# Counts of edges widened on three engines instead of two, and a new order behind the sweep, in a four-layer graph network

### What does this kernel compute?

```python
edge_index = jnp.stack([src, dst])
h = jnp.maximum(_layernorm(x), 0.0);  x = x + _L0_gnn_ref(h, ...)
# messages relu([h[src], h[dst], ea] @ mW1 + mb1) @ mW2 + mb2, mean by target,
# update relu([h, agg] @ uW1 + ub1) @ uW2 + ub2 + h, layer norm
h = jnp.maximum(_layernorm(x), 0.0);  x = x + _L1_gnn_ref(h, ...)
# h @ W1 + b1 + segment_sum(h[src], dst) @ W2 + b2
h = jnp.maximum(_layernorm(x), 0.0);  x = x + _L2_gnn_ref(h, ...)
# segment_sum(norm * (h @ W)[src], dst) + bias, norm from edge weights and degrees
h = jnp.maximum(_layernorm(x), 0.0);  x = x + _L3_gnn_ref(h, ...)
# a = 0.9 * segment_sum(h[src] * norm, dst) + 0.1 * h;  h + relu(a)
```

### Which lines change?

GpSimd becomes a third widener: all groups below 8 in layer 1, all below 4 in layer 3, and each other group with i = 2. The others go to ScalarE (i = 0, 4) and VectorE (i = 1, 3) as before. Layer 1 is multiplied in the order 0, 1, 2, 3, 5, 6, 7, 4, 8, 9, ..., so that the group with the tiles of the last piece comes later; buffers and waits go by the place in this order. TensorE's queue gets three more edits: groups 5 to 9 of layer 1 move in front of and between the transposes; layer 2's chunk j waits for the reading of transposes 0 to j, not of all; in layer 3 the output transposes of chunk j-1 stand behind the first group of chunk j, not behind all five. In layer 2's last stage the normalisation follows its addition in the same step. Banks of PSUM for `make_T1` change, as bank 1 is in use by chunk 1.

```diff
+        ORDER = {1: [0, 1, 2, 3, 5, 6, 7, 4] + list(range(8, GROUPS_1)), 3: list(range(GROUPS_1))}
+        place = {s: {m: n for n, m in enumerate(ORDER[s])} for s in ORDER}
+        def widener(s, m):
+            if m < (8 if s == 1 else 4) or m % NG == 2:
+                return "POOL"
+            return "DVE" if m % NG % 2 else "ACT"
+        def all_multiplied(s, j):
+            return max(place[s][NG * j + i] for i in range(NG)) + 1
+        def widen(eng, s, m, copy):
+            j, i, n = m // NG, m % NG, place[s][m]
...
+            if n >= 4:
+                eng.wait_ge(s_den[s], n - 3)
...
+            to = wide[n % 4][:, :, 0:32 * c].rearrange("p h (u c) -> p h u c", c=32)
+            return copy(to, of)
...
             def wait_widened(s, j):
-                for i in (NG - 1, NG - 2):
+                for i in range(NG):
                     sp.wait_ge(*widened(s, NG * j + i))
...
-            for j, tiles in enumerate(TILES):
+            def widen_group(s, m):
+                widen(pool, s, m, pool.tensor_copy).then_inc(s_con, 1)
+            def lo_part(j):
                 pool.wait_ge(s_hi, NPC + j + 1)
                 pool.tensor_tensor(tiles_of(Hr[:, :, 1, :], j), tiles_of(g3, j), tiles_of(hi_read, j), ALU.subtract)\
                     .then_inc(s_lo, 1)
+            pool.wait_ge(s_oh, NQ)
+            pool.wait_ge(s_bop, STEPS)
+            widen_group(1, 0)
+            pool.wait_ge(s_pre, NQ)
+            widen_group(1, 1)
+            widen_group(1, 2)
+            for k in range(OUTS):
+                pool.wait_ge(s_cst[k], stored_blocks())
+            for m in (3, 5, 6, 7, 4):
+                widen_group(1, m)
+            for m in range(8, GROUPS_1):
+                if widener(1, m) == "POOL":
+                    widen_group(1, m)
+            for j in range(4):
+                lo_part(j)
+            pool.wait_ge(s_den[1], GROUPS_1)
+            widen_group(3, 0)
+            pool.wait_ge(s_den[2], 2 * NC - 3)
+            widen_group(3, 1)
+            pool.wait_ge(s_den[2], 2 * NC - 2)
+            widen_group(3, 2)
+            widen_group(3, 3)
+            for j in range(4, NC):
+                lo_part(j)
+            for m in range(4, GROUPS_1):
+                if widener(3, m) == "POOL":
+                    widen_group(3, m)
...
-            pipeline((0, first_of_3), (2, root(4, 0)), (3, scaled_rows(0)), (3, split_hi))
-            act.wait_ge(s_den[2], 2 * NC - 1)
-            widen_to(3, 4, 5)
+            pipeline((0, root(4, 0)), (0, scaled_rows(0)), (0, split_hi))
             for j in range(NC):
+                widen_group(3, NG * j + 4)
+                if j + 1 < NC:
+                    widen_group(3, NG * j + 5)
                 late_part(0, j)
-                widen_to(3, NG * (j + 1), NG * (j + 2))
                 dense_read(3)(j)
...
                 if r == 0:
                     last_piece()
+                    widen_chunk(1, 1)
                     factors_begin(0)
...
-                pipeline((0, first_of_3), (0, lambda j: add_sums(j) if r == 0 else None), (1, add_O2(r)),
-                         (2, norm(4, r, more=((DINV3, rs3, nb3), (SELF3, rs2, nb2)))))
+                pipeline((0, lambda j: add_sums(j) if r == 0 else None), (1, add_O2(r)),
+                         (1, norm(4, r, more=((DINV3, rs3, nb3), (SELF3, rs2, nb2)))))
...
             def layer3(r):
-                for j in range(NC):
+                if r == 0:
+                    widen_group(3, NG + 1)
+                for j in range(1, NC):
                     if r == 0:
-                        widen_chunk(3, j + 1)
+                        widen_group(3, NG * j + 3)
+                    finish(r, j - 1)
+                    if r == 0 and j + 1 < NC:
+                        widen_group(3, NG * j + NG + 1)
+                finish(r, NC - 1)
...
             for j in range(NC - 2):
                 make_T1(j)
-            dense_group(1, 4)
+            for m in (5, 6, 7, 4):
+                dense_group(1, m)
             for j in range(NC - 2, NC):
                 make_T1(j)
+            for m in (8, 9):
+                dense_group(1, m)
             pe.wait_ge(ev["T1"], NC)
-            pipeline((0, lambda j: dense(1, j) if j else None), (1, out1(s_acc[1])))
+            pipeline((0, lambda j: dense(1, j) if j > 1 else None), (1, out1(s_acc[1])))
...
-            pe.wait_ge(ev["T2"], NC)
-            pipeline((0, lambda j: dense2(j) if j else None), (1, out2))
+            for j in range(1, NC):
+                pe.wait_ge(ev["T2"], j + 1)
+                dense2(j)
+                out2(j - 1)
+            out2(NC - 1)
             dense(3, 0)
             pe.wait_ge(ev["O2"], NC)
-            pipeline((0, lambda j: dense(3, j) if j else None), (1, out3(s_acc[3])))
+            for j in range(1, NC):
+                dense_group(3, NG * j)
+                out3(s_acc[3])(j - 1)
+                for i in range(1, NG):
+                    dense_group(3, NG * j + i)
+            out3(s_acc[3])(NC - 1)
```

More of the change, by code:

```diff
@@ L172, in gnn_kernel @@
         degw = sb("degw", [128, 4, GROUPS, 4])
+        CON = 12
         RING = 3
@@ L683, in _ @@
                 store_out(1)
-        CON = 12
         NWT = 17
@@ L895, in hi_piece, with widen_group, widen_chunk @@
                 act.activation(Hr[:, ts, 0, :], h[:, ts, :], ACT.Copy).then_inc(s_hi, 1)
-            def widen(s, m):
-                j, i = m // NG, m % NG
-                c = chunk_steps(j)[1]
-                if s == 1 and j == 0:
-                    act.wait_ge(s_lst, 32)
-                else:
-                    act.wait_ge(*landed(s, j, 0))
-                if m >= 4:
-                    act.wait_ge(s_den[s], m - 3)
-                of = count_bufs[AT_C[s][j]][:, 0:c, GT * i:GT * i + GT, :].rearrange("p u h c -> p h u c")
-                to = wide[m % 4][:, :, 0:32 * c].rearrange("p h (u c) -> p h u c", c=32)
-                act.activation(to, of, ACT.Copy).then_inc(s_wa, 1)
+            def widen_group(s, m):
+                widen(act, s, m, lambda to, of: act.activation(to, of, ACT.Copy)).then_inc(s_wa, 1)
+            def widen_chunk(s, j):
+                for m in range(NG * j, min(NG * (j + 1), GROUPS_1)):
+                    if widener(s, m) == "ACT":
+                        widen_group(s, m)
             steps = ((2, root(1, 0, PIECES)), (3, rows(1, 0, h, ACT.Identity, h, PIECES)), (4, root(2, 0, PIECES)),
@@ L946, in _ @@
                 piece_steps(q)
-            act.wait_ge(s_oh, NQ)
-            act.wait_ge(s_bop, STEPS)
-            widen(1, 0)
-            act.wait_ge(s_pre, NQ)
-            widen(1, 2)
             def bias_rows(r):
@@ L984, in stage @@
                 def stage(j):
-                    read_sums(s, j, (s_den[s], min(2 * j + 2, 2 * NC - 1) if s == 2 else NG * (j + 1)))
+                    read_sums(s, j, (s_den[s], min(2 * j + 2, 2 * NC - 1) if s == 2 else all_multiplied(s, j)))
                 return stage
-            def widen_to(s, m0, m1):
-                for m in range(m0, min(m1, GROUPS_1)):
-                    if m % NG % 2 == 0:
-                        widen(s, m)
             def late_part(r, j):
@@ L1314, in lo_piece, with widen_group @@
                 dve.tensor_tensor(Hr[:, ts, 1, :], h[:, ts, :], hi_read[:, ts, :], ALU.subtract).then_inc(s_lo, 1)
-            def widen(s, m):
-                j, i = m // NG, m % NG
-                c = chunk_steps(j)[1]
-                if s == 1 and j == 0:
-                    dve.wait_ge(s_lst, 32)
-                else:
-                    dve.wait_ge(*landed(s, j, 0))
-                if m >= 4:
-                    dve.wait_ge(s_den[s], m - 3)
-                of = count_bufs[AT_C[s][j]][:, 0:c, GT * i:GT * i + GT, :].rearrange("p u h c -> p h u c")
-                to = wide[m % 4][:, :, 0:32 * c].rearrange("p h (u c) -> p h u c", c=32)
-                dve.tensor_copy(to, of).then_inc(s_wd, 1)
+            def widen_group(s, m):
+                widen(dve, s, m, dve.tensor_copy).then_inc(s_wd, 1)
             def widen_chunk(s, j):
-                if j < NC:
-                    for i in (1, 3):
-                        widen(s, NG * j + i)
+                for m in range(NG * j, min(NG * (j + 1), GROUPS_1)):
+                    if widener(s, m) == "DVE":
+                        widen_group(s, m)
             steps = ((2, variance_V), (3, norm(1, 0, parts=PIECES)), (4, residual_piece),
@@ L1347, in _ @@
             for q in range(NQ + 1):
-                if q == NQ:
-                    dve.wait_ge(s_pre, NQ)
-                    widen(1, 1)
                 if q >= 1:
@@ L1425, in last_piece @@
                 read_A_piece(g, bank(0, 128 * len(PIECES[g])))
-                for k in range(OUTS):
-                    dve.wait_ge(s_cst[k], stored_blocks())
-                widen(1, 3)
                 ready = [(q, late, stage, SLOT[q - late][1]) for q in range(NQ, max(SLOT) + 8) for late, stage in steps
```

(5 more changed lines are left out.)

52 lines of the change are left out of this document (24 added, 28 removed).

### What does the profiler show before the change?

The page is one execution under the profiler, slowest core; times in us unless marked ns, Lnnn a source line. Parts: engine busy times, 40 slices in busy tenths (PEclk is TensorE's granted clock), DMA queues, the critical chain, the costliest instruction groups (busy, mean ns, idle before and its releaser), DMA issues.

```text
span 1004.5 us, 20964 instructions
## 1 busy us (share of the span) xinstructions
PE 865.5 (86%) x7785; PEld 793.7 (79%) x7785; DVE 640.0 (64%) x1762; ACT 549.7 (55%) x1054; POOL 465.9 (46%) x456
## 2 busy tenths in 40 slices
PE   1518889887888988799999999969999999998986
PEld 1418878887888878799999999758888888876765
DVE  6345886968787887686899989657533111164362
ACT  2515666665665665567778788655550011149661
POOL 3277777777777777777777776000000000010000
PEclk9859999999999999899999999979999999999996
DMA  6833566667566655876666666630639677854100
GB/s 172 200 93 77 166 168 174 176 161 230 172 177 180 175 171 159 135 202 177 166 183 180 174 177 173 218 106 1 211 126 395 244 283 268 300 153 131 38 22 24
DMA packets 117411, 169.16 MB, mean 168 GB/s; under 512 B 17287, under 2 KB 83485, under 8 KB 117306
## 3 DMA queue, kind: packets, MB, share of 16 engines
q1 hardware_dynamic: 97674, 136.82, 42.8%
q0 software_dynamic: 13872, 28.32, 12.8%
q10 hardware_dynamic: 5760, 2.62, 1.1%
HBM read 109.26 MB, written 58.45 MB: 167 GB/s over the span
## 4 chain that ended last, share of the span: by engine, by line
PE 49%; POOL 28%; issue 9%; DMA 6%; DVE 5%; ACT 2%; SPq 1%; DVEq 0%; ACTq 0%
POOL room L722 27%; PE ps L1802 14%; PE ps L1817 13%; PE ps L1643 4%; PE ps L1677 4%; PE ps L1644 4%; PE ps L1657 3%; DMA edge_windows<-room 3%; DMA room<-p_rows,idx 3%; PE ps L1787 2%; DVE wide_room L1328 1%; PE ps L1675 1%; DVE hT L1510 1%; PE ps L1630 1%; DMA ST<-in_edge_weight 1%
## 5 line engine op out<-in xcount | busy, mean ns | idle before, releaser
L722 POOL DMA_INDIRECT room<-p_rows,idx x416 | 438.0, 1053 | 126.8 <-issue 123.4
L1643 PE MATMUL ps<-room,ident 128*128 128x128 f32 x832 | 174.9, 293 | 76.7 <-DMA room<-p_rows,idx 48.7
L1643 PEld LDWEIGHTS ps<-room,ident 128*128 128x128 f32 x832 | 131.3, 199 | 83.4 <-DMA room<-p_rows,idx 55.4
L1677 PE MATMUL ps<-room 128*128 128x100 bf16 x2400 | 170.0, 208 | 0.0
L1644 PE MATMUL ps<-room 128*128 128x128 f32 x832 | 166.5, 283 | 0.0
L835 ACT ACTIVATE g<-ps 128x512 f32<-128x512 f32 x104 | 62.2, 598 | 173.3 <-PE ps L1644 171.9
L1227 DVE TENSOR_TENSOR room<-room,Wp 128x800 bf16<-128x800 bf16 x300 | 155.2, 571 | 0.0
L1675 PE MATMUL ps<-room 128*128 128x100 bf16 x800 | 152.0, 208 | 0.0
L1677 PEld LDWEIGHTS ps<-room 128*128 128x128 bf16 x2400 | 148.3, 97 | 3.5
L1817 PE MATMUL ps<-room,h 128*128 128x256 f32 (+1 forms) x650 | 136.3, 371 | 1.7 <-DVE hT L1419 1.7
L1802 PE MATMUL ps<-wide_room,parts 128*128 128x512 f32 (+1 forms) x520 | 124.4, 396 | 13.8 <-DVE wide_room L1328 8.7
(11 more groups left out here) (189 smaller groups left out, 1207.4 us busy)
## 6 DMA issues: line engine op xcount, KB each, us to landing
weight_blocks<-room SPq DMA_DIRECT2D x100, 400.0 KB
room<-weight_blocks SPq DMA_DIRECT2D x12, 3200.0 KB
room<-dst_row SPq DMA_DIRECT2D x104, 128.0 KB
room<-count_blocks SPq DMA_DIRECT2D x8, 1600.0 KB
count_blocks<-room SPq DMA_DIRECT2D x100, 100.0 KB
room<-p_rows,idx POOLq DMA_INDIRECT x416
first_c<-count_blocks SPq DMA_DIRECT2D x4, 1600.0 KB
edge_windows<-room SPq DMA_DIRECT2D x1, 3328.0 KB
```

The costliest lines, as they stand in the source:

```text
L722: return pool.indirect_dma_start(to, None, table, bass.IndirectOffsetOnAxis(ap=at, axis=0))
L1643: pe.matmul(to, ident[:, :], G[:, n % GS, c, :], start=True, stop=False)
L1677: weighed = pe.matmul(bank(6 + hh)[:, at], lo, movw[:, k, a, i, :, t], start=a == 0, stop=a == PARTS - 1)
```

### How long did it take before?

| what | value |
|---|---|
| median of 3 runs | 1008.1 us (1006.5 to 1008.93) |
| the profiled execution | 1006.4 us, its span 1004.5 us |
| TensorE busy | 865.5 us (86%) |
| VectorE busy | 640.0 us (64%) |
| ScalarE busy | 549.7 us (55%) |
| GpSimd busy | 465.9 us (46%), nearly all of it gathers in the sweep |
| mean granted TensorE clock | 0.953 of full |

### What happened to the run time?

Run time went down by 3.9%.

The changed kernel takes 969.2 us (median of 9 runs, 964.9 to 972.5) against 1007.9 us (10 runs, 1006.1 to 1009.6). The ratio is 0.9614 with a 95% interval of 0.9596 to 0.9633. The forecast was 972 with a range of 962 to 984. Most of the three microseconds between comes from the sweep's end, which was sized too small. Several experiments came out otherwise than expected in a part: c0, e1, e4, e6, e7, e9 and e10.

What follows compares the result with a forecast made beforehand. TensorE was taken to bound the two long layers, so only the seams and layer 3 could gain: 9.2 + 1.7 + 22.9 + 2.1 = 35.9 us off 1008.1 gives 972.2, called 972, range 962 to 984.

Steps and rivals of the forecast that it cites:

- the sweep's end: From the sweep's last one-hots through layer 1's first groups: GpSimd's widening and the new group order gain 9.2 us.
- GpSimd's price: GpSimd's time to widen 2560 uint8 elements: 2.7 us taken, 6.4 kept as alternative, 15 from the iota row.
- GpSimd becomes the bound: Rival, chance 0.05: GpSimd's queue limits layers 1 and 3; break-even at 9 us a group, about 1107 us at 15.
- two-input rate: Rival, chance 0.16: GpSimd converts at 6.4 us a group, the sweep-end gain is gone; 981 us.
- The lock: At the sweep's end, VectorE instructions with two SBUF inputs wait out GpSimd's widenings; piece A starts 3.3 us later.
- the lock costs little: Rival, chance 0.22: VectorE hardly waits for GpSimd at the sweep's end; gain there 16.1 instead of 9.2, time 965 us.
- Pay for nothing here: At the sweep's end, taking widenings of groups 0 to 3 (5.6 and 4.6 us) off VectorE and ScalarE gains nothing.
- Layer 1's fifth worth nothing: In layer 1, ScalarE losing one of three widenings per 13.4 us chunk gains nothing, as TensorE has no idle time.
- T2's wait: Before layer 2, TensorE waits for two copies of the transposes instead of seven; gain 1.7 us.
- Layer 2 into 3, and layer 3: From layer 2's last sums through layer 3: TensorE's waits for widening go, except two stalls of 1.4 us; gain 22.9 us.
- ScalarE holds output j-1: Rival, chance 0.07: in layer 3 ScalarE delays each output, up to 3.7 us in five chunks; 990 us.
- The tail: At the kernel's end, only output 6's one tile is left to read after the last transpose; gain 2.1 us.

Runs made afterwards that it cites:

- c0: The changed kernel run once more, unaltered, as the control for the other runs; ratio 0.9615 to the kernel before, 967.6 us.
- e1: Changed kernel, but GpSimd starts its first widening only when the sweep's last addition is done; ratio 0.9602, 966.8 us.
- e4: Changed kernel with layer 3's output transposes of a chunk again behind all five groups of the next chunk; ratio 0.9820, 989.8 us.
- e6: Changed kernel with layer 3's groups 0 to 3 back on ScalarE and VectorE, ahead of the last layer-2 sums; ratio 0.9661, 970.6 us.
- e7: Changed kernel plus e1's wait, T1 copies before group 8's widening, layer 3's group 4 on GpSimd, chunk 0's sums read before late rows; 964.7, again 965.0 us.
- e9: Changed kernel with layer 1's groups 0 to 3 back on ScalarE and VectorE, GpSimd starting with group 5; ratio 0.9622, 971.2 us.
- e10: e7 without the wait of e1; ratio 0.9617, 969.3 us.
- e2: Changed kernel with GpSimd widening each of layer 1's groups 0 to 7 twice, doubling its price; ratio 0.9682, 975.3 us.
- e5: Changed kernel with the third group (i = 2) of each later chunk of layers 1 and 3 back on ScalarE; ratio 0.9637, 968.8 us.
- e8: Changed kernel, but layer 2's TensorE again waits for all seven copies of the transposes; ratio 0.9632, 972.2 us.
- e3: Changed kernel with layer 1's old group order and TensorE queue, GpSimd still widening groups 0 to 7; ratio 0.9728, 979.0 us.

### Why the prediction held, and where its sizes were off

- **What bounds the kernel** was read rightly: the gain came out of the seams and layer 3, and the two long layers stayed as they were.
- **GpSimd's price.** 2.7 us taken from the one-input copy of the earlier trace rows, 2.32 measured; 6.4 and the iota were never near. The point from which it shows, 4.1 us a group, is roughly borne out: it is the time from the start of group 5's cast to TensorE's coming to group 4, shared by four groups, which is 3.3 us in the first profile, 4.2 in c0 and 4.4 in e2, where 4.8 gave a stall for GpSimd. (The prediction's own rows, 648 and 666.1, give 4.5.) "GpSimd becomes the bound" and "two-input rate" fall by this alone.
- **The step that was mis-sized is the sweep's end: 9.2 us predicted, 13.1 measured in the first profile, 10.9 in c0** (10.9 to 11.5 in the five profiles that lost the clock). Its end, from the transposes to the outputs, was right (15.3 predicted; 15.8 measured in the first profile, 657.51 to 673.29, and 15.1 in c0). What was off lies ahead of the transposes. The last addition was put 11.4 us behind the one-hots and came at 8.9. The three operations were each given a full cast of 2.7 us and their own 0.4; with casts of 2.32 the third is done at 7.6 and not at 9.4, and only 1.3 us, not 2.0, lie behind them. And group 0 was given 4.1 us; it took that in c0 and 2.61 in the first profile, while piece A, given 1.6 us at full clock, took 3.1 in c0. These terms can't be had nearer from the trace of before: the same idle time gave either.
- **Two of the named signs agree by luck.** The last addition was to come at about 641 and the outputs at about 674; the first profile has 641.2 and 673.3, but only because its sweep ended 2.8 us later than that of before. Counted from the one-hots they came 2.5 and 3.9 us earlier than forecast; c0 has them at 638.0 and 672.4.
- **The lock itself is right**, and its rival's mechanism fell: three two-input operations waited out three casts. The times alone would not have decided it. The transposes ended 25.3 us behind the one-hots in the first profile and 28.2 in c0, where "the lock costs little" had them at 22.8 and the forecast at 29.7, and a gain of 13.1 us is nearer to that rival's 16.1 than to 9.2. The last addition, though, is only 0.7 us later than before, as the lock's 4.4 us took the place of VectorE's own widening of 2.82. The Trainium skill (SBUF — State Buffer, "Who interferes with whom") has the order of issue decide which side waits, and that side in full. The trace agrees on both sides: VectorE's 0.42 us became 2.42, one cast of 2.32 longer at most, and GpSimd's pair 4.97 instead of 4.6, longer by nearly one VectorE instruction of 0.42. The lock also met the last piece, whose chain the forecast gave up to 3 us for it. Here is the longest of its waits, an addition that takes 0.56 us alone (VectorE's order of time); with the others it makes 3.7 us. The low part was done at 663.7, and TensorE came to group 4 only 1 us later.

```profile
656.45 2.56 DVE L1346 TENSOR_TENSOR x<-x,h 128x384 f32<-128x384 f32 x1
```

- **"Pay for nothing here"** was said of the removed widenings 0 to 3, and e9 bears it out: with them back on ScalarE and VectorE, "first" is 43.1 against 43.3, less apart than its scatter.
- **Layer 1's fifth worth nothing:** e5, yes.
- **T2's wait, 1.7 us:** 1.8 in the profile (from 773.18 - 768.61 = 4.57 between the transposes and layer 2 to 2.73), 1.9 in e8.
- **Layer 2 into 3, and layer 3, 22.9 us:** 23.2. The two stalls were put at 1.4 each and measured 1.38 and 0.87. VectorE's two widenings in front of the last sums are worth 2.7 of it (e6), the place of the outputs nearly all else (e4, 21.8). The earlier normalisation of layer 2's last stage and VectorE's new order in layer 3 weren't taken back alone.
- **"ScalarE holds output j-1"** fell: in the steady chunks TensorE has no idle time, steps of 12.1 us as predicted.
- **The tail, 2.1 us:** 2.3, from the last transpose at 961.8 to the end at 966.8 where it was 7.3.
- The sum: 13.1 + 1.8 + 23.2 + 2.3 = 40.4 less the 2.8 us by which this profile's sweep ended later is 37.6, the difference of the spans (37.7). Predicted were 35.9; the medians differ by 38.7.

What the prediction didn't ask is how much of the gain needs GpSimd at all. The runs answer it in part: e3 and e4 take away the order and leave GpSimd its groups, and lose 10.6 and 21.8 us. The three experiments that take groups from GpSimd (e5, e6, e9) lose 0, 2.7 and 0. Only its groups 4 to 7 of layer 1, which the new order asks for in a row, weren't taken away from it; what they would cost on the other engines is open. The fastest version is e7, 964.7 and 965.0 us in two sets of rounds. Its two edits in layer 3 make "rest" 1.6 us shorter, but e10 has them too, and with a ratio of 0.9617 its times can't be told from the changed kernel's; so what makes e7 the faster one is not shown.

### What carries over to other kernels?

When an engine stalls at a seam, first look for work that is already fed and could stand in front of the wait: one output product moved behind one group (21.8 us), and groups 5 to 7 moved ahead of group 4 and of the last transposes (10.6 us), are worth 32 of 38 us here with GpSimd's widening in place; GpSimd's share was worth 3 us where parts of it were taken away alone. The price of an engine that takes over work matters only above the point from which it shows; that point (4.1 us, measured 3.3 to 4.4) could be worked out from the trace of before. And a stall that is removed is worth what is late next: e1, e6 and e7 each moved the time by less than the wait that they moved, since a second chain stood close behind.

### What did the runs show of the hardware?

- GpSimd turns 128x2560 uint8 into fp32r in 2.32 us, faster than VectorE (2.81) and level with ScalarE (2.33).
- A VectorE instruction with both inputs in SBUF waits for a GpSimd cast in progress, whatever its own size: 0.16 us became 2.17 on 128x2 elements (e1), 0.42 became 2.42 on 128x256. Instructions with one input did not pay: the statistics between them took their usual 0.49 us. VectorE's own widening of 2.81 us, the second of these rows of its order of time in the changed kernel, overlaps a GpSimd cast (889.74 to 892.06) and is no longer than elsewhere; the first, with two inputs, took 0.97 us, 0.8 more than alone, beside a GpSimd subtraction (886.12 to 887.41), as in the earlier trace rows.

```profile
886.46 0.97 DVE L1145 SCALAR_TENSOR_TENSOR nb<-mv,rs 128x1 f32<-128x1 f32 x1
...
887.75 2.81 DVE L473 CAST wide_room<-room 128x2560 fp32r<-128x2560 uint8 x1
```

- After 2.7 us of idle time TensorE's group 0 ran at full clock in one profile and in part or whole at the lower level in seven others (2.61 against 3.9 to 4.2 us for the same group), so that a single profile of such a place is uncertain by 2 to 3 us.
